# ViT tower: patch tiles 1 to 4 embedded in three rounded passes split on chip, weight loads and pieces reordered

## The chip, the cores and the metric

One core of one Trainium2 chip. The metric is the device time of one execution of the program, in microseconds. Engines: PE is TensorE (PEld its weight loads), DVE is VectorE, ACT is ScalarE, POOL is GpSimd, SP is SyncE, which here only issues transfers. ACTq, SPq and POOLq are those engines as issuers of transfers.

## What is computed

A vision transformer tower of depth one over 16 images of 3 x 96 x 96, in f32:

```python
def reference(x, ...):                     # cut to what matters
    patches = patchify(x)                  # 16 images x 36 patches x 768
    proj = einsum('bnk,dk->bnd', patches, W) + b                     # D = 256
    h = concat([class_token, proj], axis=1) + pos_embedding          # 37 tokens an image
    h = h + attention(layernorm(h))        # 16 heads of 64, Wq Wk Wv Wo with biases, band of 129
    h = h + moe(layernorm(h))              # 8 experts, top 2, hidden 1024, capacity 93, exact gelu
    return h
```

## The kernel before

The 16 x 37 = 592 tokens stand in five tiles (`TILES`): 0 to 3 with 128 tokens, 4 with 80. Everything is written out by hand: one program for each engine, with semaphores between them, and each engine runs its own instructions strictly in the order written.

**Embedding.** `embed(t)` (L868) makes bank t of PSUM out of six f32 matmuls (`PC` = 768 / 128; the profile records two for each) of `patches_sb[:, t]` with `wT_sb`, and one more (L880) that adds position, bias and class token: a selector `sel_sb` of 39 rows picks rows of `emb_sb` (37 positions, the bias, the class token).

**Layer norm of a tile.** A round over three engines: ScalarE copies the bank to `h_sb` (L423), VectorE takes the moments (L549, L551), ScalarE the square root (L408), VectorE the reciprocal and `ln_sb` (L557, L563). TensorE transposes `ln_sb` (L895), ScalarE rounds the transpose to `lnT_hi` (L415), VectorE makes the rest `lnT_lo` (L569). In ScalarE's loop over t (L421) the order is h copy, square root, and from t = 2 on the rounding of transpose t - 2. In VectorE's loop (L581) it is moments, `lnT_low(t - 2)`, `normalise(t)`; at t = 2 the first four `weight_high` pieces stand ahead of all that. TensorE does `embed(t)` and, from t = 2 on, `transpose_ln(t - 2)` behind it.

**Split weights.** The attention weights are used in three rounded passes: hi x hi, hi x lo, lo x hi. `w_raw` is cut into twelve pieces of 128 x 512 (`W_PIECES`; i = 2 is wv, 0 wq, 1 wk). VectorE rounds a piece (`weight_high`, L577), GpSimd subtracts it from the raw one (L334). `project_v` (L900) starts when the four wv pieces have their low halves, all five h tiles are there and `transpose_ln(3)` is issued; it takes 72 matmuls of 512 columns, VectorE adds the bias (L599) and rounds pieces 4 to 11 in between. Then 17 units of `project_qk` (L915), behind a wait for all twelve low halves. Attention, routing and the experts follow.

**Transfers.** SyncE issues on one queue, in order: patches 0 (two halves), patches 1, consts, patches 2, 3, 4, wv, wq, wk, wo. ScalarE issues wT (two halves), `emb`, `emb_sel`. GpSimd issues bv, bqk, bo and the router's arrays once consts are there. The first expert's weights are issued when the last embedding matmul is done.

The lines around the start of the v projection:

```python
            for t in range(NT):                 # VectorE
                if t == 2:
                    for k in range(V_PIECES):
                        weight_high(k)
                dve.wait_ge(h_ready, t + 1)
                moments(t)
                if t >= 2:
                    lnT_low(t - 2)
                normalise(t)
            lnT_low(NT - 2)
```

## Time and profile before

| | us |
|---|---|
| runs | 213.26, 212.99, 211.59; median 212.99 |
| the profiled execution | 212.89 |
| its span | 211.1 |
| TensorE busy | 186.2 (88% of the span) |
| VectorE busy | 135.6 (64%) |
| ScalarE busy | 97.0 (46%) |
| GpSimd busy | 105.9 (50%) |

The profile is one execution; its span runs from the first to the last instruction. Matmuls overlap, so a busy TensorE isn't one at its peak, and the duration of one matmul is longer than the distance to the next. A busy share is a mean over stages with different limits, so a stage is read by what ended its waits last. The chain of waits is followed back from the last instruction: at each step to what released it.

### The profile page before, as it was taken

What the parts mean: (1) busy time and instruction counts of PE and PEld (TensorE: products, weight loads), DVE (VectorE), ACT (ScalarE), POOL (GpSimd) and SP (SyncE); (2) the same over time, 40 slices, a digit from 0 to 9 for tenths busy, and PEclk for the clock granted to TensorE, in tenths of its full rate; (3) what the DMA queues carried; (4) which work ended last, traced back from release to release, by engine and by line L of the source; (5) the groups of instructions that cost most, each with busy time, mean ns of one, the idle gap of its engine ahead of it and who ended that gap; (6) DMA issues with size and microseconds to landing.
All of it is one profiled execution on the core that took longest, in us unless ns stands there. A gap on an engine that the chain in (4) does not pass through costs nothing.

```text
span 211.1 us, 4129 instructions
## 1 busy us (share of the span) xinstructions
PE 186.2 (88%) x1547; PEld 164.1 (78%) x1547; DVE 135.6 (64%) x302; ACT 97.0 (46%) x345; POOL 105.9 (50%) x95
## 2 busy tenths in 40 slices
PE   6899899999998999988899998498999999999600
PEld 2677576699887888866889997398999999999500
DVE  0047799730165678777677689952579986669535
ACT  0251300046787555686876235345865556751000
POOL 1157277779023333354331325900775788778770
PEclk9999999999999999999999999969999999999965
DMA  6999990000000000661100299920069992000342
GB/s 193 369 381 360 302 326 3 0 2 3 0 5 0 0 5 0 222 216 68 45 0 3 58 341 322 381 93 3 2 189 289 354 368 73 18 21 23 95 142 85
DMA packets 15867, 28.28 MB, mean 134 GB/s; under 512 B 832, under 2 KB 11557, under 8 KB 15755
## 3 DMA queue, kind: packets, MB, share of 16 engines
q1 hardware_dynamic: 14672, 25.26, 35.2%
q0 software_dynamic: 784, 1.85, 3.1%
q10 hardware_dynamic: 392, 0.92, 1.3%
q8 instruction: 12, 0.20, 0.4%
q14 instruction: 7, 0.06, 0.1%
HBM read 26.84 MB, written 1.18 MB: 133 GB/s over the span
## 4 chain that ended last, share of the span: by engine, by line
PE 55%; DVE 16%; ACT 10%; DMA 7%; POOL 4%; issue 4%; SPq 2%; POOLq 1%; ACTq 0%; DVEq 0%
PE bank L934 12%; PE bank L1172 12%; PE bank L1188 8%; ACT e_sb L445 7%; PE bank L1022 7%; DMA w_raw<-wv 6%; PE bank L1059 3%; PE bank L911 3%; PE bank L1003 3%; POOL far_sb L393 3%; DVE w_hi L577 3%; PE bank L990 2%; DMA far_sb<-y_rows,row_at 2%; DVE v_sb L599 1%; DVE neg_max L624 1%
## 5 line engine op out<-in xcount | busy, mean ns | idle before, releaser
L385 POOL TENSOR_TENSOR w_lo<-w,w_hi 128x1024 fp32r<-128x1024 f32 x16 | 40.0, 2519 | 21.5 <-ACT w_hi L498 21.5
L352 POOL TENSOR_TENSOR e_sb<-e_sb,row_inv 111x444 f32<-111x444 f32 (+1 forms) x24 | 20.0, 843 | 39.1 <-DVE row_inv L643 39.1
L445 ACT ACTIVATE e_sb<-bank,neg_max 111x111 f32<-111x111 f32 (+1 forms) x96 | 31.7, 353 | 16.0 <-DVE neg_max L624 15.0
L1172 PE MATMUL bank<-xe_sb,w 128*128 128x93 f32 x256 | 29.7, 274 | 0.7 <-DVE xe_sb L771 0.7
L1172 PEld LDWEIGHTS bank<-xe_sb,w 128*128 128x128 f32 x256 | 29.2, 192 | 0.9 <-issue 0.9
L934 PE MATMUL bank<-lnT_hi,w_hi 128*128 128x296 f32 x64 | 20.7, 324 | 1.2 <-DVE qT_sb L657 1.1
L498 ACT ACTIVATE w_hi<-w 128x1024 fp32r<-128x1024 f32 x16 | 16.0, 1050 | 12.1 <-PE bank L1188 12.1
L830 DVE TENSOR_TENSOR hidden_lo<-hidden_sb,hidden_hi 128x372 fp32r<-128x372 f32 x16 | 21.2, 1323 | 0.5
L445 ACT ACTIVATION_READ_ACCUMULATOR e_sb<-bank,neg_max 111x1 f32 (+1 forms) x96 | 20.7, 216 | 0.0
L934 PE MATMUL bank<-lnT_hi,wqk_lo 128*128 128x296 f32 x64 | 19.2, 299 | 0.0
L934 PE MATMUL bank<-lnT_lo,w_hi 128*128 128x296 f32 x64 | 19.0, 297 | 0.0
L532 ACT ACTIVATE hidden_sb<-bank,b_sb 128x93 f32<-128x93 f32 x64 | 16.2, 340 | 5.7 <-PE bank L1172 5.7
L828 DVE CAST hidden_hi<-hidden_sb 128x372 fp32r<-128x372 f32 x16 | 9.8, 611 | 13.7 <-ACT hidden_sb L532 13.7
L1188 PE MATMUL bank<-w_hi,hidden_hi 128*93 128x256 f32 x64 | 18.4, 287 | 0.2 <-issue 0.2
L1188 PE MATMUL bank<-w_lo,hidden_hi 128*93 128x256 f32 x64 | 18.0, 281 | 0.0
L1188 PE MATMUL bank<-w_hi,hidden_lo 128*93 128x256 f32 x64 | 18.0, 281 | 0.0
L334 POOL TENSOR_TENSOR wqk_lo<-w_raw,w_hi 128x512 fp32r<-128x512 f32 x8 | 12.3, 1564 | 6.3 <-DVE w_hi L577 6.3
L877 PE MATMUL bank<-wT_sb,patches_sb 128*128 128x256 f32 (+1 forms) x60 | 14.3, 385 | 1.1 <-DMA wT_sb<-wT 0.8
L934 PEld LDWEIGHTS bank<-lnT_hi,w_hi 128*128 128x128 f32 x64 | 12.0, 188 | 2.9 <-DVE qT_sb L657 1.4
L877 PEld LDWEIGHTS bank<-wT_sb,patches_sb 128*128 128x128 f32 (+1 forms) x60 | 10.5, 182 | 4.4 <-DMA patches_sb<-patches 1.0
L657 DVE TENSOR_SCALAR qT_sb<-bank,bqk_sb 128x296 f32<-128x296 f32 x7 | 3.6, 517 | 15.7 <-PE bank L934 15.7
L634 DVE COPY eT_sb<-bank 111x444 f32<-111x444 f32 (+1 forms) x24 | 12.6, 559 | 1.2 <-PE bank L990 1.2
(143 smaller groups left out, 451.0 us busy)
## 6 DMA issues: line engine op xcount, KB each, us to landing
w<-w SPq DMA_DIRECT2D x16, 1024.0 KB, 8.2
patches_sb<-patches SPq DMA_DIRECT2D x4, 384.0 KB, 7.8
w_raw<-wv SPq DMA_DIRECT2D x1, 1024.0 KB, 11.8
w_raw<-wq SPq DMA_DIRECT2D x1, 1024.0 KB, 15.0
w_raw<-wk SPq DMA_DIRECT2D x1, 1024.0 KB, 16.9
wo_sb<-wo SPq DMA_DIRECT2D x1, 1024.0 KB, 19.2
wT_sb<-wT ACTq DMA_DIRECT2D x2, 384.0 KB, 5.2
b_sb<-b SPq DMA_DIRECT2D x1, 744.0 KB
```

The source lines that it names most:

```text
L352: pool.tensor_tensor(e, e, row_inv[0:n, g % 2, b, :].unsqueeze(2).to_broadcast([n, 4, n]), ALU.mult).then_inc(norm_ready, 1)
L385: pool.tensor_tensor(w2_lo[e][:, cs, :], w2_sb[e][:, cs, :], w2_hi[e % 2][:, cs, :].bitcast(f32), ALU.subtract).then_inc(w2_lo_ready, 1)
L445: act.activation(e_sb[0:n, g % 2, b, j, 0:n], score_bank(g, b)[0:n, j * W3:j * W3 + n], ACT.Exp, bias=neg_max[0:n, g % 2, b, j:j + 1], acc ...
L498: act.activation(w2_hi[e % 2][:, cs, :], w2_sb[e][:, cs, :], ACT.Copy).then_inc(w2_hi_ready, 1)
L532: act.activation(hidden_sb[:, e % 2, c, :], bank[UP_BANKS[q]][:, k * CAP:(k + 1) * CAP], ACT.Gelu, bias=b1_sb[:, e, c:c + 1]).then_inc(gel ...
L634: dve.tensor_copy(eT_sb[0:n, g % 2, b, :, 0:n], bank[E_BANKS[b]][0:n, 0:4 * W3].rearrange("p (j n) -> p j n", j=4)[:, :, 0:n])\
L830: dve.tensor_tensor(hidden_lo[:, e % 2, cs, :], hidden_sb[:, e % 2, cs, :], hidden_hi[:, e % 2, cs, :].bitcast(f32), ALU.subtract).then_in ...
L877: mm(dst, patches_sb[:, t, c, 0:n], wT_sb[:, c, :], start=c == 0, stop=False)
L934: last = mm(dst, w, x[:, c, tokens], start=c == 0 and k == 0, stop=c == DC - 1 and k == 2)
L1022: last = mm(bank[WO_BANKS[t]][0:n, 0:D], x, w[:, c, :], start=c == 0 and k == 0, stop=c == PAIRS - 1 and k == 2)
L1172: last = mm(bank[UP_BANKS[q]][:, k * CAP:(k + 1) * CAP], w1_sb[e][:, c, hc * 128:(hc + 1) * 128], xe_sb[:, c, e, :], start=c == 0, stop=c ...
L1188: last = mm(bank[DOWN_BANKS[e % 2]][0:CAP, 0:D], x, w[:, c, :], start=c == 0 and k == 0, stop=c == HC - 1 and k == 2)
```

## The change

- Patch tiles 1 to 4 go through TensorE in three rounded passes of six matmuls each: `patches_hi` x `wT_hi`, `patches_hi` x `wT_lo`, `patches_lo` x `wT_hi`. Tile 0 stays in f32.
- The halves are made on chip. ScalarE rounds patches 1 and 2 before its loop over the tiles, patches 3 at t = 0 and patches 4 at t = 1, both ahead of the h copy of that step. VectorE makes `wT_hi`, `wT_lo` and `patches_lo` of tile 1; GpSimd makes `patches_lo` of tiles 2, 3 and 4, ahead of its pieces of the attention weights.
- Position table and selector have 112 rows instead of 39: rows 0 to 38 carry the rounded table, rows 64 to 102 the rest of it, so that one rounded matmul adds both. ScalarE rounds table and selector, VectorE makes the rest.
- ScalarE loads its table for the square root at the start.
- SyncE issues wv between patches 3 and patches 4 (before: behind patches 4).
- VectorE's four wv pieces move from t = 2 to t = 3 of its loop. The twelve pieces go by halves of the columns. The q and k units start behind eight low halves, and the wait for all twelve stands ahead of the last of the 17.
- The new arrays lie in memory that v, q and k take later.

```diff
--- before.py
+++ after.py
@@ -20,6 +20,8 @@
 SLOTS = EXPERTS * CAP
 HALF_SLOTS = SLOTS // 2
 EMB_ROWS = SEQ + 2
+EMB_LOW = 64
+EMB_STACK = 112
 TILES = [(s, min(128, TOKENS - s)) for s in range(0, TOKENS, 128)]
 NT = len(TILES)
 PER = 3
@@ -126,8 +128,15 @@
         const_sb = sb("const_sb", [128, C_END], f32)
         maskL = sb("maskL", [128, W3], bf16)
         maskR = sb("maskR", [128, 4, W3], bf16)
-        emb_sb = sb("emb_sb", [EMB_ROWS, D], f32)
-        sel_sb = sb("sel_sb", [EMB_ROWS, TOKENS], f32)
+        patches_hi = sb("patches_hi", [128, NT, PC, 128], f32r, r_qk)
+        patches_lo = sb("patches_lo", [128, NT, PC, 128], f32r, r_qk + 4 * NT * PC * 128)
+        wT_hi = sb("wT_hi", [128, PC, D], f32r, r_v)
+        wT_lo = sb("wT_lo", [128, PC, D], f32r, r_v + 4 * PC * D)
+        emb_sb = sb("emb_sb", [EMB_STACK, D], f32, r_v + 8 * PC * D)
+        emb_hi = sb("emb_hi", [EMB_STACK, D], f32r, r_v + 8 * PC * D + 4 * D)
+        emb_parts = sb("emb_parts", [EMB_STACK, D], f32r, r_v + 8 * PC * D + 8 * D)
+        sel_raw = sb("sel_raw", [EMB_STACK, TOKENS], f32, r_v + 8 * PC * D + 12 * D)
+        sel_sb = sb("sel_sb", [EMB_STACK, TOKENS], f32r, r_v + 8 * PC * D + 12 * D + 4 * TOKENS)
         bqk_sb = sb("bqk_sb", [128, 2, PAIRS], f32)
         rw_sb = sb("rw_sb", [128, DC, EXPERTS], f32)
         rb_sb = sb("rb_sb", [1, EXPERTS], f32)
...
@@ -253,7 +265,10 @@
         assert EARLY + len(LATE_AT) == len(QK_UNITS) and len(LATE_PLACES) == len(AT)
         WO_STEP = NG - 2
 
-        W_PIECES = [(i, c, half) for i in (2, 0, 1) for c in range(DC) for half in range(2)]
+        W_PIECES = [(i, c, half) for of in ((2,), (0, 1)) for half in range(2) for i in of for c in range(DC)]
+        QK0_PIECES = 8
+
+        POOL_LOW = (2, 3, 4)
         V_PIECES = 4
         WO_PIECES = 4
 
@@ -270,12 +285,17 @@
             for i in range(2):
                 cs = slice(i * PC // 2, (i + 1) * PC // 2)
                 sp.dma_start(patches_sb[:, 0, cs, :], patches[:, 0, cs, :]).then_inc(patch0_in[i], 16)
+            def load_w(i, w):
+                sp.dma_start(w_raw[:, i, :, :], w.rearrange("(c p) n -> p c n", p=128)).then_inc(w_in[i], 16)
+
             for t in range(1, NT):
                 sp.dma_start(patches_sb[:, t, :, :], patches[:, t, :, :]).then_inc(patches_in[t], 16)
                 if t == 1:
                     sp.dma_start(const_sb[:, :], consts).then_inc(const_in, 16)
-            for i, w in ((2, wv), (0, wq), (1, wk)):
-                sp.dma_start(w_raw[:, i, :, :], w.rearrange("(c p) n -> p c n", p=128)).then_inc(w_in[i], 16)
+                elif t == 3:
+                    load_w(2, wv)
+            load_w(0, wq)
+            load_w(1, wk)
             sp.dma_start(wo_sb[:, :, :], wo.rearrange("(c p) n -> p c n", p=128)).then_inc(wo_in, 16)
 
             def load_expert(e):
@@ -325,6 +345,11 @@
             pool.dma_start(rb_sb[:, :], rb.unsqueeze(0)).then_inc(router_in, 16)
             pool.dma_start(b1_sb[:, :, :], b1).then_inc(b1_in, 16)
 
+            for t in POOL_LOW:
+                pool.wait_ge(patch_hi_ready, t)
+                pool.tensor_tensor(patches_lo[:, t, :, :], patches_sb[:, t, :, :], patches_hi[:, t, :, :].bitcast(f32),
+                                   ALU.subtract).then_inc(patch_lo_ready[t], 1)
+
             for k, (i, c, half) in enumerate(W_PIECES):
                 cols = slice(half * 512, (half + 1) * 512)
                 pool.wait_ge(w_hi_ready, k + 1)
@@ -400,7 +425,7 @@
                 cs = slice(i * PC // 2, (i + 1) * PC // 2)
                 act.dma_start(wT_sb[:, cs, :], wT[:, cs, :]).then_inc(wT_in[i], 16)
             act.dma_start(emb_sb[:, :], emb).then_inc(emb_in, 16)
-            act.dma_start(sel_sb[:, :], emb_sel).then_inc(emb_in, 16)
+            act.dma_start(sel_raw[:, :], emb_sel).then_inc(emb_in, 16)
 
             def std_of(i):
                 n = TILES[i % NT][1]
@@ -417,8 +442,22 @@
                     act.activation(lnT_sb[:, :, s:s + n], src, ACT.Copy).then_inc(lnT_ready, 1)
 
 
+            def high_patches(t):
+                act.wait_ge(patches_in[t], 16)
+                act.activation(patches_hi[:, t, :, :], patches_sb[:, t, :, :], ACT.Copy).then_inc(patch_hi_ready, 1)
+
+            act.wait_ge(zeros_ready, 1)
+            act.activation(warm[:, :], zeros_bf[0:1, 0:1], ACT.Sqrt).then_inc(sqrt_table, 1)
+            act.wait_ge(emb_in, 32)
+            act.activation(emb_hi[:, :], emb_sb[:, :], ACT.Copy).then_inc(emb_hi_ready, 1)
+            act.activation(emb_parts[0:EMB_LOW, :], emb_sb[0:EMB_LOW, :], ACT.Copy).then_inc(emb_ready, 1)
+            act.activation(sel_sb[:, :], sel_raw[:, :], ACT.Copy).then_inc(sel_ready, 1)
+            high_patches(1)
+            high_patches(2)
             act.wait_ge(const_in, 16)
             for t, (s, n) in enumerate(TILES):
+                if t + 3 < NT:
+                    high_patches(t + 3)
                 act.wait_ge(patch_mm, t + 1)
                 act.activation(h_sb[0:n, t, :], bank[EMBED_BANKS[t]][0:n, 0:D], ACT.Copy).then_inc(h_ready, 1)
                 std_of(t)
@@ -578,8 +617,24 @@
 
             dve.memset(zeros_bf[:, :], 0.0).then_inc(zeros_ready, 1)
 
+            for i in range(2):
+                cs = slice(i * PC // 2, (i + 1) * PC // 2)
+                dve.wait_ge(wT_in[i], 16)
+                dve.tensor_copy(wT_hi[:, cs, :], wT_sb[:, cs, :]).then_inc(wT_hi_ready, 1)
+            for i in range(2):
+                cs = slice(i * PC // 2, (i + 1) * PC // 2)
+                dve.wait_ge(wT_hi_ready, i + 1)
+                dve.tensor_tensor(wT_lo[:, cs, :], wT_sb[:, cs, :], wT_hi[:, cs, :].bitcast(f32), ALU.subtract)\
+                   .then_inc(wT_lo_ready, 1)
+            dve.wait_ge(emb_hi_ready, 1)
+            dve.tensor_tensor(emb_parts[EMB_LOW:EMB_STACK, :], emb_sb[EMB_LOW:EMB_STACK, :],
+                              emb_hi[EMB_LOW:EMB_STACK, :].bitcast(f32), ALU.subtract).then_inc(emb_ready, 1)
+            dve.wait_ge(patch_hi_ready, 1)
+            dve.tensor_tensor(patches_lo[:, 1, :, :], patches_sb[:, 1, :, :], patches_hi[:, 1, :, :].bitcast(f32),
+                              ALU.subtract).then_inc(patch_lo_ready[1], 1)
+
             for t in range(NT):
-                if t == 2:
+                if t == 3:
                     for k in range(V_PIECES):
                         weight_high(k)
                 dve.wait_ge(h_ready, t + 1)
@@ -865,19 +920,41 @@
         def _(pe):
             mm = pe.matmul
 
-            def embed(t):
+            def embed_whole(t):
                 s, n = TILES[t]
                 dst = bank[EMBED_BANKS[t]][0:n, 0:D]
-                if t:
-                    pe.wait_ge(patches_in[t], 16)
                 for c in range(PC):
-                    if t == 0 and c % (PC // 2) == 0:
+                    if c % (PC // 2) == 0:
                         pe.wait_ge(patch0_in[c // (PC // 2)], 16)
                         pe.wait_ge(wT_in[c // (PC // 2)], 16)
                     mm(dst, patches_sb[:, t, c, 0:n], wT_sb[:, c, :], start=c == 0, stop=False)
+
+            def embed_high(t):
+                s, n = TILES[t]
+                pe.wait_ge(patch_hi_ready, t)
+                for c in range(PC):
+                    if t == 1 and c % (PC // 2) == 0:
+                        pe.wait_ge(wT_hi_ready, c // (PC // 2) + 1)
+                    mm(bank[EMBED_BANKS[t]][0:n, 0:D], patches_hi[:, t, c, 0:n], wT_hi[:, c, :], start=c == 0, stop=False)
+
+            def embed_low(t):
+                s, n = TILES[t]
+                dst = bank[EMBED_BANKS[t]][0:n, 0:D]
+                for c in range(PC):
+                    if t == 1 and c % (PC // 2) == 0:
+                        pe.wait_ge(wT_lo_ready, c // (PC // 2) + 1)
+                    mm(dst, patches_hi[:, t, c, 0:n], wT_lo[:, c, :], start=False, stop=False)
+                pe.wait_ge(patch_lo_ready[t], 1)
+                for c in range(PC):
+                    mm(dst, patches_lo[:, t, c, 0:n], wT_hi[:, c, :], start=False, stop=False)
+
+            def embed_rows(t):
+                s, n = TILES[t]
                 if t == 0:
-                    pe.wait_ge(emb_in, 32)
-                mm(dst, sel_sb[:, s:s + n], emb_sb[:, :], start=False, stop=True).then_inc(patch_mm, 1)
+                    pe.wait_ge(emb_ready, 2)
+                    pe.wait_ge(sel_ready, 1)
+                mm(bank[EMBED_BANKS[t]][0:n, 0:D], sel_sb[:, s:s + n], emb_parts[:, :], start=False, stop=True)\
+                    .then_inc(patch_mm, 1)
 
             def transpose_ln(i):
                 t = i % NT
@@ -942,10 +1019,13 @@
             last.then_inc(warm_mm, 1)
 
 
-            embed(0)
+            embed_whole(0)
+            embed_rows(0)
             pe.wait_ge(const_in, 16)
             for t in range(1, NT):
-                embed(t)
+                embed_high(t)
+                embed_low(t)
+                embed_rows(t)
                 if t >= 2:
                     transpose_ln(t - 2)
             transpose_ln(NT - 2)
@@ -956,8 +1036,10 @@
             transpose_ln(NT - 1)
             for a in range(1, len(AT)):
                 project_v(a)
-            pe.wait_ge(w_lo_ready, len(W_PIECES))
+            pe.wait_ge(w_lo_ready, QK0_PIECES)
             for u in range(EARLY):
+                if u == EARLY - 1:
+                    pe.wait_ge(w_lo_ready, len(W_PIECES))
                 project_qk(u)
 
 
@@ -1238,11 +1320,12 @@
...
+    sel = np.zeros((EMB_STACK, IMAGES, SEQ), np.float32)
+    for at in (0, EMB_LOW):
+        for i in range(SEQ):
+            sel[at + i, :, i] = 1.0
+            sel[at + (SEQ if i else SEQ + 1), :, i] = 1.0
...
+    emb = np.zeros((EMB_STACK, D), np.float32)
+    for at in (0, EMB_LOW):
+        emb[at:at + EMB_ROWS] = np.concatenate([np.asarray(L0_tok_pos_embedding)[0], np.asarray(L0_tok_b)[None],
+                                                np.asarray(L0_tok_class_token)[0]])
...
```

## Rows read from the trace of the kernel before

**Rows 1.** The page: span, and GB/s moved in 40 equal slices of it.

```profile
span 211.1 us, 4129 instructions
...
GB/s 193 369 381 360 302 326 3 0 2 3 0 5 0 0 5 0 222 216 68 45 0 3 58 341 322 381 93 3 2 189 289 354 368 73 18 21 23 95 142 85
```

**Rows 2.** Chain of waits in order of time, its start: start us, us, what.

```profile
4.11 0.43 SPq L274
...
4.58 11.82 DMA w_raw<-wv
...
20.00 0.35 DVE stats L549
...
22.50 0.35 DVE stats L549
...
24.21 0.41 DVE ln_sb L563
...
35.33 7.19 PE bank L911 x30
42.52 13.94 PE bank L934 x102
```

**Rows 3.** Timeline: start us, us, engine, line, operation [idle before, releaser]; v pieces, first v matmul.

```profile
16.42 3.58 DVE L577 CAST w_hi<-w_raw 128x512 fp32r<-128x512 f32 x4 [1.20 <-DMA w_raw<-wv]
...
16.93 5.41 POOL L334 TENSOR_TENSOR wv_lo<-w_raw,w_hi 128x512 fp32r<-128x512 f32 x4 [3.33 <-DVE w_hi L577]
...
24.88 0.47 PE L911 MATMUL bank<-w_hi,lnT_hi 128*111 128x512 f32 x1
```

**Rows 4.** Timeline of TensorE: an f32 tile; first and last of 24 rounded 256-column matmuls.

```profile
9.67 2.86 PE L877 MATMUL bank<-wT_sb,patches_sb 128*128 128x256 f32 x12 [0.28 <-DMA const_sb<-consts]
...
150.97 0.28 PE L1188 MATMUL bank<-w_hi,hidden_hi 128*93 128x256 f32 x1
...
153.71 0.28 PE L1188 MATMUL bank<-w_hi,hidden_lo 128*93 128x256 f32 x1
```

**Rows 5.** Landing times of the patches, then of wv, wq, wk; timeline row of the table's matmuls.

```profile
DMA to landing us min/median/max: 4.3/7.3/8.5
...
DMA to landing us min/median/max: 11.8/15.0/16.9
...
8.69 0.70 PE L880 MATMUL bank<-emb_sb,sel_sb 39*128 39x256 f32 x2
```

**Rows 6.** Timeline of ScalarE, copies of 256 and 1024 columns.

```profile
125.96 0.38 ACT L417 ACTIVATE lnT_sb<-bank 128x256 f32<-128x256 f32 x1 [2.33 <-PE bank L895]
126.24 0.41 ACT L468 ACTIVATE x_hi<-ln_sb 128x256 fp32r<-128x256 f32 x1
...
127.07 1.99 ACT L498 ACTIVATE w_hi<-w 128x1024 fp32r<-128x1024 f32 x2
128.96 0.28 ACT L417 ACTIVATE lnT_sb<-bank 128x160 f32<-128x160 f32 x1
```

**Rows 7.** Timeline of ScalarE and VectorE, the round of tile 1.

```profile
13.19 0.38 ACT L423 ACTIVATE h_sb<-bank 128x256 f32<-128x256 f32 x1 [0.43 <-PE bank L880]
...
14.28 0.29 ACT L408 ACTIVATE std<-mean_var,const_sb 128x1 f32<-128x1 f32 x1 [0.71 <-DVE mean_var L551]
...
14.81 0.41 DVE L563 TENSOR_SCALAR ln_sb<-h_sb,mean_var,rstd 128x256 f32<-128x256 f32 x1
```

**Rows 8.** Answers by line, ns min/median/max: VectorE's subtraction of 372 columns, GpSimd's of 1024.

```profile
L830 DVE TENSOR_TENSOR hidden_lo<-hidden_sb,hidden_hi x16: 545/547/2623, 146.7 to 193.1; 128x372 fp32r<-128x372 f32 x16
...
L385 POOL TENSOR_TENSOR w_lo<-w,w_hi x16: 2352/2496/3113, 130.9 to 189.9; 128x1024 fp32r<-128x1024 f32 x16
```

**Rows 9.** Stretches: us, busy us of each engine, granted TensorE clock, DMA share, GB/s.

```profile
5.00:24.80 19.80, 18.21 (x77) 12.52 (x78) 9.34 (x23) 6.09 (x13) 9.10 (x10) 1.00 1.03 364
134.19:137.40 3.21, 0.00 (x2) 0.00 (x1) 3.07 (x8) 0.59 (x1) 2.79 (x1) 1.00 1.05 377
137.40:140.80 3.40, 3.40 (x13) 3.40 (x14) 2.16 (x8) 1.72 (x3) 0.00 (x0) 0.52 0.39 124
```

More of the change, by code:

```diff
@@ L190, in build @@
         out_sent = sem("out_sent")
+        patch_lo_ready = [sem(f"patch_lo_ready{t}") for t in range(NT)]
         y_sent = [sem(f"y_sent{i}") for i in range(2)]
@@ L218, in build @@
             "in_far_ready way_ready row_of_ready row_part_ready row_found_ready row_at_ready far_part_ready far_gate_ready far_ready")
+        wT_hi_ready, wT_lo_ready, patch_hi_ready, emb_hi_ready, emb_ready, sel_ready, sqrt_table = sems(
+            "wT_hi_ready wT_lo_ready patch_hi_ready emb_hi_ready emb_ready sel_ready sqrt_table")
         zero_ready, w_lo_ready, hb_ready, norm_ready, x_hi_ready, x_lo_ready, upto_ready, w2_hi_ready, w2_lo_ready, wo_lo_ready = sems(
@@ L1240, in constants @@
             c[row, C_MR:C_MR + W3][mine] = 0.0
-    sel = np.zeros((EMB_ROWS, IMAGES, SEQ), np.float32)
-    for i in range(SEQ):
-        sel[i, :, i] = 1.0
-        sel[SEQ if i else SEQ + 1, :, i] = 1.0
-    return c, sel.reshape(EMB_ROWS, TOKENS)
+    sel = np.zeros((EMB_STACK, IMAGES, SEQ), np.float32)
[3 more added lines that the diff above has]
+            sel[at + (SEQ if i else SEQ + 1), :, i] = 1.0
+    return c, sel.reshape(EMB_STACK, TOKENS)
 def kernel(x, L0_tok_W, L0_tok_b, L0_tok_class_token, L0_tok_pos_embedding, L0_attn_Wq, L0_attn_bq, L0_attn_Wk,
@@ L1264 @@
         "wT": np.asarray(L0_tok_W).T.reshape(PC, 128, D).transpose(1, 0, 2),
-        "emb": np.concatenate([np.asarray(L0_tok_pos_embedding)[0], np.asarray(L0_tok_b)[None],
-                               np.asarray(L0_tok_class_token)[0]]),
+        "emb": emb,
         "emb_sel": sel, "consts": consts,
```

## The prediction

> **What bounds the kernel now.** I read the page first: the span is 211.1 us and the transfers run at 360 to 380 GB/s for most of the first 32 us [rows 1]. The profiled execution took 212.89 us, 1.8 us more than its span; the median of the runs shown is 212.99 us, so the sum below is made against 212.89 and hardly moves when read against the median. "Slower" or "faster" below means by over 1% (2.1 us), about what a measurement of this kernel can tell from no change.
>
> Then the chain of waits. It starts with the load of wv, which lands at 16.40; VectorE rounds its four pieces (16.42 to 20.00) and only then does the layer norm of tiles 2 and 3, whose rounds start at 20.00 and 22.50 and end at 24.62 [rows 2]. The v projection starts at 24.88 [rows 3], and from 35.33 on the chain is TensorE alone up to 56.46 [rows 2]. So what the start of this kernel is worth is one number: when the v projection starts. All behind it is a long TensorE stretch that moves as a block. TensorE's embedding matmuls are not on that chain, though TensorE looks busy there. GpSimd's low halves of wv end at 22.34 [rows 3], so they are a second path to the same start, with 2.5 us to spare.
>
> **The change, part by part.** *Three passes for tiles 1 to 4.* A tile in f32 has 12 recorded matmuls in 2.86 us [rows 4] and two for the position table in 0.70 us [rows 5], 3.4 us where they overlap. A rounded 256-column pass takes (153.71 - 150.97) / 23 = 0.12 us [rows 4]; 18 of them and one for the table make 2.3 us. That saves 1.1 us on each of four tiles, 4.5 us of TensorE, all off the chain; it counts at nothing unless TensorE becomes what ends last. Without that cover it would be the gain of the fourth rival.
>
> *New work on ScalarE, in front of tile 0's copy.* It now waits for the position table and the selector first. The selector landed just before 8.69, where its matmuls start [rows 5]. Both grow from 39 to 112 rows, which is 73 x (1.0 + 2.3) = 240 KB more; at 370 GB/s [rows 1] that is 0.65 us, at half of that rate 1.3 us. I take 9.6. ScalarE's copies have no row of the new widths, so I bound them: consecutive copies start 0.28 us apart at 256 columns and (128.96 - 127.07) / 2 = 0.94 us at 1024 [rows 6]; in between, 0.57 us for 592 and 0.72 us for 768. The table's two copies, the selector, and patches 1, 2 and 3 make 0.28 + 0.28 + 0.57 + 3 x 0.72 = 3.3 us, so tile 0's copy out of PSUM starts at 12.9, and its square root is done 1.3 us later (tile 1's round [rows 7]), at 14.2, or 14.8 if patches 3 are late by the new bytes. The two activation table loads become one ahead of the wait, at no gain, since ScalarE waits for the table of positions anyway.
>
> *Patches 4 now land behind wv.* SyncE issues patches 1, consts, 2, 3, wv, patches 4. Before, patches 4 were issued at 4.11 and landed 8.5 us later, at 12.6, while wv landed at 16.40 [rows 2, 5]. With the two exchanged, all that stood up to the end of wv stands up to the end of patches 4: they land at 16.4 if the extra 240 KB cost nothing, at 17.7 if they cost 1.3 us; I take 17.0. In ScalarE's queue the copy of patches 4 stands ahead of tile 1's copy out of PSUM. So ScalarE, free at 14.2 to 14.8, stands until 17.0. Queued behind it are tile 1's h, its square root, tile 2's h and the rounded transposes; VectorE waits for each, and TensorE's transposes wait for VectorE. That is the wait that takes the place of the one removed. Tile 1's copy starts at 17.0 + 0.72 = 17.7; before it was 13.19 [rows 7].
>
> *VectorE and GpSimd.* VectorE's new splits (two casts, two subtractions of wT, part of the table, the low patches 1) are all before 13.3: a subtraction of 372 columns takes 0.55 us, so 768 about 1.0 us; the worst of that line, 2.6 us [rows 8], would still end before 17.7. The cover is the wait for patches 4; without it about 1 us would be on the path. GpSimd's three low patches cost between 1.38 us (512 columns [rows 3]) and 2.50 us (1024 [rows 8]), I take 1.9; the last follows patches 4's copy and ends at about 19.7, before GpSimd's first piece of wv can come.
>
> *The four pieces of wv move behind tile 2's round.* Tile 1's round ends 2.03 us after its copy starts (13.19 to 15.22 [rows 7]): 19.8. Tile 2's round takes 2.12 to 2.50 us (22.50 to 24.62, 20.00 to 22.50 [rows 2]): 22.1. Now the pieces start, at 22.1 and not 16.42, and take 3.58 us: 25.7. Tile 3's round, 2.12 us: 27.8. The v projection follows 0.26 us later: 28.1. On the second path GpSimd ends 22.34 - 16.42 = 5.92 us after the first piece starts: 28.0. Against 24.88 that is **+3.2 us**, with ends of +2.5 (patches 4 at 16.4) and +4.5 (at 17.7, with the longer rounds).
>
> *The later waits* (eight low pieces before the first q and k units, all before the last) cost and give nothing: before, the chain passes from v (35.33 + 7.19 = 42.52) to q and k with no pause, so the wait for all low pieces was already met there, and the pieces keep their pace.
>
> *The clock.* TensorE's work on tile 4 ends at about 22.5, and then it waits until 27.8, over 5 us. Near 134.2 to 137.4 of the trace TensorE idled for 3.2 us, and its clock was 0.52 of full speed for the next 3.4 us of work, 1.2 instead of 2.4 GHz [rows 9]. In 3.4 us at 0.52 the v projection does the work of 1.8 us: **+1.6 us**. The bounds are nothing and, for twice as long a slow stretch, +3.2. The 0.3 us that TensorE waits for VectorE before 35.33 goes, since VectorE catches up: **-0.3**. The Trainium skill, "TensorE: Matmul & The Clock Gate" (section "HAM oscillation — how this bites in real kernels"), says that a wait on data re-throttles the array and the next burst starts cold; the trace agrees, with the clock of 0.52. By it the sum is what I have; without it, 1.3 less.
>
> Sum: 212.9 + 3.2 + 1.6 - 0.3 = **217.4 us**.
>
> **Rivals.** (1) *The clock holds at 2.4 GHz.* The wait is there, but what TensorE does between keeps the clock up. For: it was 1.0 over all of 5 to 24.8 us, whose 19.8 us have 1.6 us of pauses [rows 9]. Against: here the pause is 5 us in one. Time: 212.9 + 3.2 = 216.1.
>
> (2) *ScalarE doesn't wait for patches 4*, because they land before about 14.5. Then its own queue decides: tile 1's copy starts at 15.0 to 15.5, and the v projection 10.4 us later (28.1 - 17.7), at 25.6: +0.7. Time 213.6, or 214.9 with the clock fallen. Against it: wv, wq and wk land 11.8, 15.0 and 16.9 us after their issues [rows 5], each behind the one before; no row shows a transfer that overtakes an earlier one. The Trainium skill, "DMA: Bandwidth & Descriptors" (section "Two DMAs through the same engine are not ordered"), says that nothing orders transfers across the 16 engines; by that rule patches 4 could come up to 3 us earlier, which gives this rival its chance.
>
> (3) *It costs more*: the slow clock lasts twice as long, or the rounds all take the longer 2.5 us that one took beside GpSimd's work. That adds 1.6 and 0.4 us to the sum: 219.4, and more if patches 4 land at 17.7.
>
> (4) *Faster: ScalarE is never in the way.* If tiles 1 and 2 are through VectorE when wv lands (16.4 + 0.65 less the 1.2 us of patches 4: 15.8), the pieces start at 15.8 and the v projection at 15.8 + 5.9 = 21.7 us: -3.2, 209.7 us. TensorE's saving of 4.5 us is what allows it. It is decided by the start of tile 1's copy: the v projection is even with before if that starts at 14.5, and the gain exceeds 1% only if it starts before 12.4. For it: VectorE sat idle for 1.2 us before wv [rows 3]. Against: even with no wait for patches 4 I get 15.0, and 8.7 + 3.3 + 1.3 + 0.7 = 14.0 with the extra bytes free.
>
> **How the numbers follow.** The forecast has 0.45 (own range 216.0 to 219.0), rival 1 0.15, rival 2 0.20, rival 3 0.10, rival 4 0.10. The range 213.0 to 219.5 leaves out rival 4 and the far half of rival 3, 0.15. Slower: forecast, rivals 1 and 3, and the top quarter of rival 2, 0.75; within 1%: the rest of rival 2, 0.15; faster: rival 4, 0.10.
>
> **What would show it.** In the changed profile: ScalarE idle ahead of its copy of patches 4, with their transfer as releaser, until 17.0; tile 1's h copy at 17.7; first wv piece at 22.1; first v matmul at 28.1; TensorE's idle time of about 5 us before it, and a clock near 0.5 just after; q and k units as before, but 4.5 us later; from there the same rows, shifted. If the copy of patches 4 starts before 15, rival 2 holds; if the first wv piece starts before 17, rival 4. The prediction is wrong too if VectorE's wT splits, not ScalarE, end last before tile 1, or if something later than the v projection absorbs the shift, of which I see no sign: the first expert load is issued when the embedding ends, and its first user in the rows is at 127.07 [rows 6].

## The result, and the profile after

| | before | changed |
|---|---|---|
| executions | 10, median 213.13 us (211.28 to 221.91) | 10, median 223.59 us (215.95 to 229.19) |
| ratio | | 1.0203, 95% interval 1.0119 to 1.0288 |
| profiled execution | 212.89 us | 226.11 us |
| its span | 211.1 us | 224.3 us |

The change made the kernel slower. The ratio leaves out executions over 1.5% above the fastest of their kernel, so on the changed kernel's side it rests on two of ten (215.95 and 218.18 us). Five of the others took 226.1 to 229.2 us. The profiled execution is like them: it has a long stretch at half clock in the routing and the first experts, which costs about 8 us, and times so much longer also occur in the kernel before (221.91 and 221.23 us are among its ten). The last three took 219.88 to 221.06 us, and their mean clock, 0.94, is near that of the two (0.94 and 0.95) and not that of the five (0.89 to 0.91). Over the two and these three the median is 219.88 us, 3.2% above before. So the side is sure, the size less so.

The page of the changed kernel, with TensorE's granted clock in 40 slices of 5.6 us:

```profile
span 224.3 us, 4185 instructions
...
PEclk9958969999999999999999997855579999999975
```

The chain of waits of the changed kernel, its start (start us, us, what), to be read against [rows 2]:

```profile
2.16 8.40 DMA sel_raw<-emb_sel
...
11.89 0.74 ACT patches_hi L447
...
12.72 1.62 PE bank L938 x6
14.35 1.28 PE bank L946 x6
15.63 1.28 PE bank L949 x6
...
19.05 0.72 PE bank L949 x6
...
19.93 0.39 ACT h_sb L462
...
22.56 3.51 DVE w_hi L616 x4
...
33.41 13.87 PE bank L988 x60
47.27 13.95 PE bank L1011 x102
```

The chain no longer runs over the load of wv. It runs over the selector's landing (10.56), ScalarE's roundings, and then TensorE's matmuls of tiles 1 and 2. The step from v to q and k comes at 47.27 instead of 42.52, +4.75 us, and q and k take the same 13.95 us. The timeline of the changed kernel in the same stretch (start us, us, engine, line, operation, idle before and its releaser):

```profile
14.14 3.64 POOL L350 TENSOR_TENSOR patches_lo<-patches_sb,patches_hi 128x768 fp32r<-128x768 f32 x2
...
15.60 2.35 DVE L602 TENSOR_SCALAR ln_sb<-h_sb,mean_var,rstd 128x256 f32<-128x256 f32 x1
...
17.20 0.84 ACT L447 ACTIVATE patches_hi<-patches_sb 128x768 fp32r<-128x768 f32 x1 [1.83 <-DMA patches_sb<-patches]
17.95 0.36 ACT L462 ACTIVATE h_sb<-bank 128x256 f32<-128x256 f32 x1
18.11 1.83 POOL L350 TENSOR_TENSOR patches_lo<-patches_sb,patches_hi 128x768 fp32r<-128x768 f32 x1 [0.33 <-ACT patches_hi L447]
...
19.93 0.38 ACT L462 ACTIVATE h_sb<-bank 128x256 f32<-128x256 f32 x1 [0.61 <-PE bank L956]
...
22.48 3.60 DVE L616 CAST w_hi<-w_raw 128x512 fp32r<-128x512 f32 x4
...
28.96 0.77 PE L988 MATMUL bank<-w_hi,lnT_hi 128*111 128x512 f32 x1
```

Three things end almost together. ScalarE waits for patches 4 until 17.20. VectorE's normalisation of tile 0 takes 2.35 us instead of 0.41 [rows 7] and ends at 17.95, while GpSimd subtracts. Tile 2's h copy waits 0.61 us for TensorE. The stretches of the changed kernel (us, busy us of each engine, granted clock, DMA share, GB/s) show why TensorE is late, and where the rest of the profiled execution's loss lies:

```profile
8.75:12.70 3.95, 0.55 (x1) 0.29 (x2) 0.81 (x3) 2.12 (x5) 2.33 (x4) 0.82 1.04 375
12.70:16.90 4.20, 4.18 (x19) 4.20 (x20) 2.99 (x5) 1.95 (x4) 4.12 (x5) 0.50 1.03 361
...
25.00:28.60 3.60, 0.00 (x0) 0.00 (x0) 2.90 (x7) 0.83 (x3) 3.42 (x3) 0.97 0.81 241
28.60:31.70 3.10, 3.08 (x9) 2.34 (x10) 2.04 (x7) 0.83 (x3) 0.28 (x1) 0.50 1.07 376
```

```profile
140.00:144.00 4.00, 1.70 (x12) 1.39 (x11) 3.73 (x10) 2.03 (x4) 1.25 (x1) 1.00 0.94 312
144.00:148.00 4.00, 4.00 (x17) 3.79 (x15) 1.91 (x8) 1.56 (x4) 0.00 (x0) 0.55 0.00 0
...
160.00:164.00 4.00, 4.00 (x22) 3.95 (x22) 2.95 (x3) 1.61 (x8) 2.61 (x2) 0.50 0.00 0
164.00:168.00 4.00, 4.00 (x34) 4.00 (x32) 1.24 (x3) 0.89 (x2) 0.00 (x0) 0.89 0.02 4
```

TensorE pauses for about 3.6 us before the selector is rounded, and the next 4.2 us run at 0.50, 1.2 GHz: the first rounded tile takes 4.2 us instead of 2.3. It pauses again before the v projection, with 0.50 after that too. In the routing it pauses once more, for 2.3 us until 143.0, and then stands at 0.50 from 144.4 to 164.8 while it is busy but for one gap of 0.33 us. In the kernel before that last stretch lasted 3.4 us [rows 9].

### The profile page after: what moved, and what is told of

It reads as the page before. It is cut to its first block, busy times and chain, and to the rows that moved or that the text cites. A ratio compares the mean times of both kernels' runs of the same rounds, so it can differ in the third digit from the quotient of the medians.

```text
span 224.3 us, 4185 instructions
## 1 busy us (share of the span) xinstructions
PE 194.5 (87%) x1566; PEld 176.2 (79%) x1566; DVE 141.0 (63%) x308; ACT 100.2 (45%) x352; POOL 110.5 (49%) x98
## 4 chain that ended last, share of the span: by engine, by line
PE 63%; ACT 10%; DVE 9%; DMA 5%; POOL 5%; issue 5%; ACTq 1%; POOLq 1%; DVEq 0%
PE bank L1254 14%; PE bank L1011 11%; PE bank L1270 8%; PE bank L988 8%; PE bank L1104 7%; ACT e_sb L484 6%; DMA sel_raw<-emb_sel 4%; POOL far_sb L418 4%; PE bank L1085 3%; PE bank L1141 3%; PE bank L1072 2%; DVE w_hi L616 2%; DMA far_sb<-y_rows,row_at 1%; DVE p_sb L788 1%; POOL w_lo L410 1%
## 5 line engine op out<-in xcount | busy, mean ns | idle before, releaser
L410 POOL TENSOR_TENSOR w_lo<-w,w_hi 128x1024 fp32r<-128x1024 f32 x16 | 39.1, 2462 | 30.6 <-ACT w_hi L537 30.6
L1254 PE MATMUL bank<-xe_sb,w 128*128 128x93 f32 x256 | 36.4, 310 | 0.3 <-DVE xe_sb L826 0.3
L1254 PEld LDWEIGHTS bank<-xe_sb,w 128*128 128x128 f32 x256 | 35.8, 227 | 0.6 <-issue 0.6
L883 DVE CAST hidden_hi<-hidden_sb 128x372 fp32r<-128x372 f32 x16 | 11.2, 699 | 19.8 <-ACT hidden_sb L571 19.8
L537 ACT ACTIVATE w_hi<-w 128x1024 fp32r<-128x1024 f32 x16 | 16.0, 1050 | 12.9 <-PE bank L1270 12.9
L885 DVE TENSOR_TENSOR hidden_lo<-hidden_sb,hidden_hi 128x372 fp32r<-128x372 f32 x16 | 19.1, 1195 | 0.5
L1011 PE MATMUL bank<-lnT_lo,w_hi 128*128 128x296 f32 x64 | 19.1, 298 | 0.0
L1270 PE MATMUL bank<-w_lo,hidden_hi 128*93 128x256 f32 x64 | 18.3, 286 | 0.0
L1270 PE MATMUL bank<-w_hi,hidden_lo 128*93 128x256 f32 x64 | 18.3, 286 | 0.0
L679 DVE TENSOR_REDUCE neg_max<-bank 111x4 f32<-111x444 f32 (+1 forms) x24 | 12.8, 555 | 0.7 <-PE bank L1060 0.5
L1085 PE MATMUL bank<-eT_sb,v_sb 111*64 111x111 f32 (+1 forms) x192 | 11.2, 257 | 2.3 <-DVE oT_lo L704 2.3
## 6 DMA issues: line engine op xcount, KB each, us to landing
w_raw<-wk SPq DMA_DIRECT2D x1, 1024.0 KB, 17.7
```

What stands on the lines that cost most here:

```text
L410: pool.tensor_tensor(w2_lo[e][:, cs, :], w2_sb[e][:, cs, :], w2_hi[e % 2][:, cs, :].bitcast(f32), ALU.subtract).then_inc(w2_lo_ready, 1)
L537: act.activation(w2_hi[e % 2][:, cs, :], w2_sb[e][:, cs, :], ACT.Copy).then_inc(w2_hi_ready, 1)
L885: dve.tensor_tensor(hidden_lo[:, e % 2, cs, :], hidden_sb[:, e % 2, cs, :], hidden_hi[:, e % 2, cs, :].bitcast(f32), ALU.subtract).then_in ...
L1011: last = mm(dst, w, x[:, c, tokens], start=c == 0 and k == 0, stop=c == DC - 1 and k == 2)
L1085: last = mm(bank[OUT_BANK][64 * b:64 * b + 64, j * W3:j * W3 + n], v_sb[0:n, a, head * HD:(head + 1) * HD], eT_sb[0:n, g % 2, b, j, 0:n], ...
L1254: last = mm(bank[UP_BANKS[q]][:, k * CAP:(k + 1) * CAP], w1_sb[e][:, c, hc * 128:(hc + 1) * 128], xe_sb[:, c, e, :], start=c == 0, stop=c ...
```

## Experiments

Ratios are to runs of the kernel before beside the kernel named, with a 95% interval.

**Patches 4 ahead of wv again.**

```diff
-                elif t == 3:
-                    load_w(2, wv)
+            load_w(2, wv)
             load_w(0, wq)
```

> The changed kernel with wv issued behind patches 4 again. Theory A (the wait for patches 4 alone sets the rounds): patches 4 are copied at 15.4 us and not 17.2, tile 1's h copy starts at 16.1 and not 17.95, the v projection at 27.1 and not 28.96, so 1.8 us off. Rival A2 (GpSimd's subtractions of patches 2 and 3 hold VectorE's normalisation of tile 0 for 2.35 us, until 17.95, so that it is the next to end last): tile 1's moments start at 17.95 instead of 18.34 and the v projection only 0.4 us earlier, at 28.5. In both the first wv piece must not start before wv lands at about 17.1.

Measured: ratio 1.0301 (1.0228 to 1.0375), not faster than the changed kernel at all. Timeline of VectorE and GpSimd:

```profile
14.64 5.18 DVE L601 TENSOR_SCALAR ln_sb<-h_sb,mean_var,rstd 128x256 f32<-128x256 f32 x1
19.75 0.41 DVE L587 BATCH_NORM_STATS2 stats<-h_sb 128x6 f32<-128x256 f32 x1
...
23.40 3.62 DVE L615 CAST w_hi<-w_raw 128x512 fp32r<-128x512 f32 x4
...
14.27 5.40 POOL L349 TENSOR_TENSOR patches_lo<-patches_sb,patches_hi 128x768 fp32r<-128x768 f32 x3
```

The first wv piece starts 0.9 us later than in the changed kernel, and the v projection at 29.76. Both theories missed. With patches 4 there in time, GpSimd makes its three subtractions without a break (14.27 to 19.67), and VectorE's normalisation, issued at 14.64, ends only behind the last of them, at 19.82. In the changed kernel GpSimd had a break of 0.33 us before 18.11, while it waited for patches 4, and the normalisation ended at 17.95. So the wait that I had predicted as the loss hides a longer one. The Trainium skill, "GPSIMD Engine Reference" (section "8. Key points"), says that GpSimd shares its SBUF interfaces with VectorE, and that VectorE's instructions in a two-port mode or with two SBUF inputs contend with it. The rows agree that the two contend, though none shows which mode this instruction runs in. They show the size too: 5.18 us against 0.41, and an end 0.15 us behind GpSimd's last subtraction (19.82 against 19.67), so not a slower instruction but one that stands until GpSimd pauses.

**TensorE kept busy before the v projection**, 28 matmuls ahead of the transposes of tile 3:

```diff
+            for _ in range(28):
+                mm(bank[7][:, 0:D], patches_hi[:, 1, 0, :], wT_hi[:, 0, :], start=True, stop=True)
             transpose_ln(NT - 2)
```

> The changed kernel with 28 rounded 256-column matmuls (about 3.4 us) on operands already there, into a bank not yet in use, in TensorE's pause of 3.6 us before the v projection. Theory: the clock then stays at 1.0 into the v projection, whose first 6 matmuls took 0.63 us each instead of 0.40; the v projection starts at 29.0 as before and ends about 1.3 us earlier (the step from v to q and k at 46.0 and not 47.3). Rival: the pause isn't what lowers the clock, and the first v matmuls stay at 0.63 us.

Timeline of TensorE, with the 28 matmuls first:

```profile
23.11 3.60 PE L1032 MATMUL bank<-wT_hi,patches_hi 128*128 128x256 f32 x28
28.00 0.44 PE L972 MATMUL bank<-const_sb,ln_sb 128*128 128x128 f32 x2 [1.29 <-DVE ln_sb L602]
28.19 0.48 PE L988 MATMUL bank<-w_hi,lnT_hi 128*111 128x512 f32 x1
28.51 0.39 PE L988 MATMUL bank<-wv_lo,lnT_hi 128*111 128x512 f32 x1
```

The v matmuls take 0.39 us from the second one on; the clock was 1.00 in all stretches from 20 to 60 us. From the first v matmul to q and k it took 45.79 - 28.19 = 17.6 us, against 47.27 - 28.96 = 18.3 in the changed kernel and 17.6 before. So the pause does lower the clock, but the price is 0.7 us against the changed kernel's profile, not 1.3. q and k start 1.5 us earlier than there, but 0.8 of them lie before the v projection, nearly all of that before the 28 matmuls can act: the first wv piece starts at 21.80 here and at 22.48 there, with the same code up to it. One profile against another is therefore good to some 0.7 us in this stage. The ratio was 1.0291 (1.0215 to 1.0367), with two of six executions at 226 to 227 us: the time of the whole varies with something later.

**The order of transfers alone, in the kernel before:** wv issued at `t == 3` of the loop, ahead of patches 4.

> The kernel before with only the order of wv and patches 4 exchanged. Theory: TensorE doesn't need patches 4 before 20.2, so nothing waits for them; wv lands at 15.3, its pieces start there, and the v projection starts when the last h tile is copied, at about 24.2: 0.7 us faster than before. Rival (the exchange by itself is the loss): slower than before by a microsecond or more, with an embedding matmul of tile 4 waiting for patches 4.

Ratio 0.9999 (0.9963 to 1.0036). The first wv piece started at 15.12 instead of 16.42, and the q and k units at 42.11 instead of 42.52: 0.4 us, not to be measured in the whole. The exchange by itself is harmless.

**The shift alone, in the kernel before:** 20 matmuls of 512 columns ahead of `project_v(0)`, behind a wait for operands that were there already.

```diff
+            for _ in range(20):
+                mm(bank[7][:, :], lnT_hi[:, 0, 0:128], w_hi[:, 2, 0, 0:512], start=True, stop=True)
             project_v(0)
```

> The kernel before with 20 additional 512-column matmuls (4.7 us) right before the v projection, which moves all that follows by the same time as the change did and keeps TensorE busy meanwhile. Theory S (the shift alone decides how the clock behaves after the pause in the routing): many executions show the slow stretch of some 20 us after the routing that the profile of the changed kernel has at 144 to 165, so times scatter between 217.5 and 228. Rival (the shift has no part in it): 217.7, as narrow as the kernel before, with the clock back at 1.0 within 4 us after the pause in the routing.

Ratio 1.0202 (1.0122 to 1.0282), q and k at 46.64: a shift of 4.1 us gives the same ratio as the change. Two of six executions took 225.2 us, four 215.2 to 217.8. In the kernel before, run beside it, 5 of 18 took 220.9 to 221.1 and one 239.2. So the long slow stretch is no property of the change; these counts are too small to say that a shift makes it likelier.

**VectorE makes all low patches**, and GpSimd's loop over them is gone, first with the change's order of transfers, then with patches 4 ahead of wv:

```diff
+            low_patches(1)
+            low_patches(2)
...
                 moments(t)
+                if t < 2:
+                    low_patches(t + 3)
```

> The changed kernel with its order of transfers kept, VectorE making the low patches 2, 3 and 4. Theory A3: the wait for patches 4 until about 17.2 stays and is enough alone: the first wv piece starts at 22.2 to 23.0 and the v projection at 28.3 to 29.3, as in the changed kernel, though no normalisation is held up. Rival (GpSimd's hold is the whole loss): the v projection starts at 27 or earlier.

> The changed kernel with both suspected causes undone: wv is issued behind patches 4 again, and VectorE, not GpSimd, makes the low patches 2, 3 and 4 (2 ahead of its loop, 3 and 4 behind the moments of tiles 0 and 1). Theory A3 (either of two things sets the rounds: the wait for patches 4, or GpSimd's subtractions that hold VectorE's normalisation, 2.35 us in the changed kernel and 5.18 us with patches 4 first): no normalisation takes over 0.8 us before the wv pieces, the first wv piece starts at about 20.3 and not 22.5 or 23.4, the v projection at about 26.5 and not 29.0 or 30.0. Rival (something else in VectorE's or ScalarE's queue is the next to end last): the v projection again starts at 28.5 or later.

Chain of waits of the first of the two, then of the second:

```profile
4.44 12.29 DMA patches_sb<-patches
...
17.60 0.28 ACT h_sb L457
...
22.05 3.49 DVE w_hi L611 x4
...
47.19 13.95 PE bank L1012 x102
```

```profile
12.71 1.62 PE bank L938 x6
...
18.84 0.71 PE bank L949 x6
...
19.71 0.39 ACT h_sb L456
...
22.35 3.51 DVE w_hi L610 x4
...
46.96 13.95 PE bank L1011 x102
```

No normalisation ahead of the wv pieces took more than 0.41 us in either: the hold goes with GpSimd's subtractions. With the change's order the chain runs over patches 4, as predicted, and nothing is gained (47.19 against 47.27; ratio 1.0302, 1.0248 to 1.0356). With patches 4 first, theory A3 missed: the wv pieces start at 22.3 and not 20.3, since tile 2's h copy waits for TensorE, which ran tile 1 at half clock (ratio 1.0286, 1.0233 to 1.0339). That is a third thing that can end last.

**The pause in the routing filled**, in both kernels (16 and 14 matmuls):

```diff
             dispatch(2)
+            for _ in range(16):
+                mm(bank[5][:, 0:HALF_SLOTS], x_hi[:, 0, 0:128], p_sb[:, 0, 0:4, :].rearrange("p e c -> p (e c)"),
+                   start=True, stop=True)
             count(4)
```

> The kernel before with 16 rounded 372-column matmuls (2.7 us) on operands already there, into a free bank, in TensorE's pause of 3.2 us in the routing (134.2 to 137.4), ahead of the last count. Theory C (that pause lets the clock fall; what follows before the first down projection are f32 93-column matmuls, in which it doesn't come back, so that a fall that comes late costs some 20 us at half clock): the clock stays at 1.0 from there on, the time is 211.3 (212.9 less the 1.5 us that 3.4 us at half clock lose), and executions at 221 disappear. Rival: the pause has no part in it; 212.9, with some at 221 as before.

> The changed kernel with 14 such matmuls (2.3 us) in the same pause of the routing, 140.7 to 143.0 in its profile. Theory C: the executions at 226 to 229 disappear, and the time is 216.0 to 217.5, the shift of the v projection and its slower start alone against the kernel before with the same matmuls: 4.7 us. Rival (the slow stretch of 144 to 165 comes from the change itself, whatever the pause does): executions at 226 to 229 stay at about half.

Stretches of the kernel before with the 16 matmuls, which answer to [rows 9]:

```profile
134.00:138.00 4.00, 3.47 (x23) 3.16 (x22) 3.73 (x10) 1.11 (x3) 2.86 (x1) 1.00 1.06 368
138.00:142.00 4.00, 3.26 (x22) 3.00 (x21) 2.56 (x8) 2.56 (x5) 0.00 (x0) 1.00 0.09 28
```

The clock stays at 1.00. VectorE's timeline and the chain of the changed kernel with the 14:

```profile
15.02 2.77 DVE L602 TENSOR_SCALAR ln_sb<-h_sb,mean_var,rstd 128x256 f32<-128x256 f32 x1
...
21.74 3.57 DVE L616 CAST w_hi<-w_raw 128x512 fp32r<-128x512 f32 x4
```

```profile
46.56 13.95 PE bank L1011 x102
```

The kernel before gives 211.54 us, twelve executions within 211.06 to 212.34, ratio 0.9972 (0.9941 to 1.0003); the changed kernel 217.78 us, six within 216.20 to 218.83, ratio 1.0286 (1.0237 to 1.0334). No execution at 221 or at 226 to 229 is left in either, and there is none in the four later runs with these matmuls, 30 executions. Without them there were 5 of 14 at 224.4 to 226.0 in the two variants with VectorE's low patches, run beside these, none of 17 in the kernel before beside them, and 4 of 17 at 220.9 to 221.6 in the kernel before beside the later four. Theory C stands: without the pause the long stretch does not come. The gain in the median of the kernel before isn't clear of noise, as the interval reaches 1.

With the long stretch gone the change costs 217.78 - 211.54 = 6.2 us in the medians. The profiled execution of the changed kernel, the fastest of the six at 216.20, has q and k at 46.56, 4.2 us behind the 42.39 of the other, is 4.7 us longer in all, and still shows 0.63 from 134 to 138 us. What the other five spend beyond that stays open.

The same profile shows that the three things do not all bind each time. TensorE's pause for the selector was 2.47 us there, and its first six matmuls of tile 1 took 0.95 us, full clock, against 1.62 in the changed kernel's own profile.

**All three undone together**, and the third alone, both with the 14 matmuls in the routing. TensorE is kept busy while it would wait for the selector:

```diff
             embed_whole(0)
+            pe.wait_ge(wT_hi_ready, 1)
+            for _ in range(26):
+                mm(bank[7][:, 0:D], wT_hi[:, 0, 0:128], wT_hi[:, 0, :], start=True, stop=True)
             embed_rows(0)
```

> The changed kernel with three causes undone together: wv behind patches 4, the low patches on VectorE, and 26 rounded 256-column matmuls (3.1 us) between tile 0's matmuls and its table row, so that TensorE doesn't pause there; and the 14 matmuls in the pause of the routing. Theory A4 (three waits end within half a microsecond of each other: patches 4 at 17.2, GpSimd's hold until 17.9, and TensorE at half clock from 12.7 to 17 after its pause of 3.6 us for the selector; undoing one or two gains next to nothing): tiles 1 and 2 run at 0.12 us a matmul, the first wv piece starts at about 20.2 and the v projection at about 26.3, 2.6 us before the changed kernel's 28.96; the time is about 215.3 against 217.8 with the routing matmuls alone, still 3.5 above the kernel before with them (211.5). Rival (a fourth binder): v projection at 28 or later, 217.5.

> The changed kernel with only the 26 matmuls that keep TensorE from pausing for the selector, and the 14 in the routing. Theory A4: the clock is 1.0 from 12.7 to 17, TensorE is no longer on the chain, but the copy of patches 4 at about 17.0 ends last: v projection at 28.3 to 28.8, 217.3. Rival (the cold tiles are the whole loss): v projection at 27 or earlier, 216 or less.

Timeline of the first, and its chain:

```profile
19.89 3.59 DVE L610 CAST w_hi<-w_raw 128x512 fp32r<-128x512 f32 x4
...
26.36 0.77 PE L988 MATMUL bank<-w_hi,lnT_hi 128*111 128x512 f32 x1
```

```profile
2.16 7.83 DMA sel_raw<-emb_sel
...
45.50 13.95 PE bank L1011 x102
```

214.96 us (214.57 to 215.41), ratio 1.0102 (1.0056 to 1.0147). The first wv piece at 19.89, the v projection at 26.36, and q and k at 45.50: 2.6, 2.6 and 1.8 us earlier than in the profile of the changed kernel, and 1.9, 1.8 and 1.1 us earlier than in that of the changed kernel with the routing matmuls (21.74, 28.20, 46.56). In time it is 2.8 us less than that kernel's 217.78. Each of the three alone, and patches 4 together with GpSimd's hold, had gained nothing in time, as theory A4 had it; the other two pairs weren't run. (The v projection starts at half clock again, behind a pause of 3.94 us, and takes 45.50 - 26.36 = 19.1 us up to q and k, 1.5 more than before.) The chain then hangs on the selector's landing and the work of ScalarE and VectorE behind it. 3.4 us above 211.54 are left, of which q and k start 3.1 us later (45.50 against 42.39). How much of that comes from the wv pieces' place behind tile 2's round wasn't tested by itself.

With the third alone undone the time is 218.12 us, ratio 1.025 (1.0201 to 1.0299), no gain. Its timeline, ScalarE, VectorE's chain row and GpSimd:

```profile
16.85 0.84 ACT L447 ACTIVATE patches_hi<-patches_sb 128x768 fp32r<-128x768 f32 x1 [1.79 <-DMA patches_sb<-patches]
...
14.51 5.40 POOL L350 TENSOR_TENSOR patches_lo<-patches_sb,patches_hi 128x768 fp32r<-128x768 f32 x3
```

```profile
15.29 4.78 DVE ln_sb L602
```

Here patches 4 were rounded by 17.7 and GpSimd, which began 0.4 us later than in the changed kernel, had not finished its second subtraction. It found its third without a break, and the normalisation stood until 20.07. The v projection started at 29.99. So a race of some tenths decides between a hold of 2.35 and of 4.8 us, and theory A4's 28.3 to 28.8 for the v projection missed. That may be why the changed kernel with the routing matmuls scatters over 2.6 us; that wasn't tested by itself.

**The kernel before with wv first and the 16 matmuls**, and with the shift and the 16:

> The kernel before with wv issued ahead of patches 4 and the 16 matmuls in the pause of the routing. The v projection starts at 24.2 to 24.5 and not 24.9; 211.1, all executions within 1.5 us, the fastest version here. Rival: the order of transfers gives nothing measurable on top of the routing matmuls: 211.5.

> The kernel before with 20 additional 512-column matmuls ahead of the v projection (the step from v to q and k then comes at 46.6, against 47.3 in the changed kernel and 42.5 before) and the 16 in the routing. Theory S' (a shift costs itself): 211.5 + 4.2 = 215.7. Rival (the shift also moves where in the routing the clock falls, as in the changed kernel with the routing matmuls, where it was 0.63 from 134 to 138): 217 or more.

The first: 211.61 us (210.69 to 211.92), ratio 0.9944 (0.9909 to 0.9979), the fastest version against its own runs of before; q and k start at 41.83. It beats both kernels. Whether wv first adds anything to the 16 matmuls is not decided, since the interval of these alone (0.9941 to 1.0003) overlaps this one. The second: 216.21 us, 4.7 above 211.54, with q and k at 46.43, 4.0 us later than 42.39: the shift passes through whole, and some tenths more. Its stretch from 134 to 138 us is at 0.61:

```profile
134.00:138.00 4.00, 4.00 (x23) 3.64 (x23) 2.44 (x7) 0.00 (x0) 3.63 (x4) 0.61 1.09 382
```

So that fall of the clock does not need the three passes. Nor does it need a shift: wv first with the 16 matmuls had 0.67 from 128 to 132 us, while the shift without the routing matmuls stood at 1.00 up to 140 us, and the kernel with all three undone didn't fall there either. What brings it stays open.

## Why the prediction was right, and where its steps missed

The side was right, and the time, 217.4, agrees with 1.0203 x 213.13 = 217.5. That it agrees to 0.1 us is luck. The ratio rests on two executions that are 2.2 us apart, and with the routing matmuls in both kernels the change costs 6.2 us, not 4.5. Inside the sum two misses of opposite sign nearly cancel: the v projection starts 4.1 us later and not 3.2, and then loses 0.7 us and not 1.3. The steps:

- **The start of the v projection sets what the early part costs.** Right: q and k moved by 4.75 us (predicted 4.5), and in the kernel before, moving them by about 4 us cost 4.3 us in the ratio (1.0202), 4.7 with the routing matmuls.
- **Patches 4 land at 17.0, are copied from there, tile 1's h at 17.7.** Right: 17.20 and 17.95. The release order behind it was right too: first wv piece at 22.48 (22.1), v at 28.96 (28.1). The 0.9 us in which v is later are 0.4 before the pieces and 0.5 behind them: tile 3's round took 28.57 - 25.99 = 2.6 us, its normalisation beside GpSimd, where I took 2.12, and the transposes ran at half clock.
- **The selector lands at 9.6, tile 0's copy starts at 12.9.** Mis-sized: it landed at 10.56 and the copy started at 14.00. Between the two the roundings took 3.4 us, as sized (3.3). In the other profiles of the changed kernel's variants the selector landed between 9.6 and 10.6. The wait for patches 4 covers this on ScalarE, but not on TensorE, as the next step shows.
- **That this wait is the one that costs.** This step failed, in two terms that I had priced at nothing. "VectorE and GpSimd": I bounded VectorE's subtractions and GpSimd's durations, but not what GpSimd's subtractions do to VectorE's normalisation, though [rows 2] had one round of 2.50 beside one of 2.12. It measured 2.35 us, and 5.18 without the wait for patches 4. "Three passes, all off the chain": TensorE was on the chain. I worked out its pause before the v projection and not the one of 3.6 us that the later selector makes behind tile 0, after which tile 1 took 4.2 us and not 2.3. In the changed kernel with the routing matmuls, where the pause was 2.47 us, it didn't.
- **The clock at the start of v, +1.6 - 0.3.** The mechanism was right, 0.50 over 28.6 to 31.7, so rival 1 is out, but the terms were mis-sized: together 0.7 us in v as a whole, and 1.5 with all three undone. The pause ahead was 3.6 us and not over 5, since TensorE's work on tile 4 ended at 25.0 and not 22.5.
- **Rival 2, patches 4 in time: 213.6 to 214.9.** Its condition was made, and the result was 1.1 us worse in the start of q and k. Only with the other two undone did the kernel come to 214.96, and that with the routing matmuls.
- **Rival 4, faster, allowed by TensorE's 4.5 us.** Not seen. With all three undone the wv pieces start at 19.9, not 15.8: the selector lands at 10.0, and the roundings and rounds of three tiles stand between.
- **"From there the same rows, shifted."** Failed for most single executions: the clock in the routing and the first experts doesn't shift along.

## What to carry to other kernels

Before TensorE time is traded for ScalarE, VectorE and GpSimd time, follow the engine order of those three up to the next thing that TensorE has to wait for: here matmuls shorter by an estimated 4.5 us (from the rows of a tile) came with a start of q and k that was 4.75 us later, since the roundings, and the transfers that they wait for, stood ahead of the layer norms. Where undoing the wait at the end of the chain gains nothing, look for others that end within a few tenths of it, and undo them together. Where two profiles of one kernel differ by 0.7 us in a stage, take a gain of some tenths in one profile as nothing. Try filling TensorE's longer pauses where the work behind them is long and dense: with 16 matmuls whose result is not used the kernel before had no execution above 212.34 us, where it otherwise had some near 221, and with wv first besides it was 0.6% faster.

## What the runs showed of the hardware

- VectorE's normalisation of 128x256 f32 from SBUF, 0.41 us alone, stood for 2.35, 2.77, 3.04, 4.78 and 5.18 us beside GpSimd's subtractions. In the profiles with 2.35, 4.78 and 5.18 it ended 0.15 to 0.17 us behind the last of GpSimd's unbroken series, so it stood through two or three of them. The moments of the same size were not held: 0.43 us at 18.34, inside GpSimd's subtraction of 18.11 to 19.94.
- After TensorE's pauses of 3.2, 3.6, 3.9 and 4.7 us the next work was at 1.2 GHz at once. After shorter ones it varied. After 2.30 us (until 143.0, changed kernel) the clock fell 1.4 us into the work, and after 2.85 us (patches 4 first) 0.9 us into it. After 2.30 us (patches 4 first, selector), 2.47 us (changed kernel with the routing matmuls, selector) and 2.75 us (third alone undone, ahead of v) it did not fall.
- Rounded matmuls had the clock back 2.7 us (v projection) to 5.4 us (tiles 1 and 2) after they began. In the profile of the changed kernel it did not come back in the 14 us of f32 93-column matmuls of the up projections, from 148.6 to 162.8; it came back at 164.8, 1.4 us after the rounded matmuls of the first down projection had begun.
